# A decoder layer's quantised feed-forward in two token halves, with a scaled fp16 high/low input and conv taps read from PSUM

## The diff under test

Feed-forward input (`FfnInput`, in `close_cross`): the codes are multiplied by their token's scale and kept as an fp16 high part (ScalarE) and an fp16 low part (VectorE); both are transposed and copied into `xsT`. The diagonal matmuls and `rep` are gone from this stage, and the weight's scale goes into new conv taps `m.taps`. In `feed_forward` the first product sums high and low part over a half of the tokens (1025 columns, with one neighbour of the other half) into three banks; there are 16 units (half, tile). ScalarE applies the middle tap and VectorE the left and the right tap, both straight from PSUM. GpSimd has neither tap additions nor scaling. The quantisation of the first half's two groups is put among the units of the second half. Scaling is all on VectorE and rounding on ScalarE.

```diff
 # FfnInput.tokens_dve, behind the rounding to rounded (unchanged)
+        nc.vector.tensor_scalar(self.rounded[:, b % 2], self.rounded[:, b % 2], MAGIC, QMAX, ALU.subtract,
+                                ALU.min).then_inc(self.integral, 1)
+    def tokens_low(self, dve, b):
         for t in range(4):
-            nc.vector.tensor_scalar(self.xq[:, 4 * b + t], self.rounded[:, b % 2, t], MAGIC, QMAX, ALU.subtract,
-                                    ALU.min).then_inc(self.xq_ready, 1)
-            last = nc.vector.tensor_scalar(self.diag[:, b % 2, t], m.ident, m.dequant[:, 0, 4 * b + t:4 * b + t + 1], None,
-                                           ALU.mult)
+            dve.wait_ge(self.xs_hi, 4 * b + t + 1)
+            last = nc.vector.scalar_tensor_tensor(out=self.xs[:, b % 2, 1, t], in0=self.rounded[:, b % 2, t],
+                                                  scalar=m.dequant[:, 0, 4 * b + t:4 * b + t + 1],
+                                                  in1=self.xs[:, b % 2, 0, t], op0=ALU.mult, op1=ALU.subtract)
 # FfnInput.tokens_pe
-        for s in range(8):  ... transposes of xq
-        for t in range(4):  ... matmuls ones_sq x diag
+        for part in range(2):
+            for s in range(8):
+                last = nc.tensor.transpose(self.bank16(2 * b + part)[:, P * s:P * s + P],
+                                           self.xs[:, b % 2, part, s % 4, P * (s // 4):P * (s // 4) + P], m.ident16)
 # FfnInput.tokens_act
-        nc.scalar.activation(m.xqT[:, :, here], self.bank16(b).rearrange(...), ACT.Copy).then_inc(self.xq_copied, 1)
-        nc.scalar.activation(m.rep[:, here], self.rep_ps(b), ACT.Copy).then_inc(self.rep_copied, 1)
+        for t in range(4):
+            nc.scalar.activation(self.xs[:, b % 2, 0, t], self.rounded[:, b % 2, t], ACT.Copy,
+                                 scale=m.dequant[:, 0, 4 * b + t:4 * b + t + 1]).then_inc(self.xs_hi, 1)
+        act.wait_ge(self.xs_T, b + 1)
+        for part in range(2):
+            nc.scalar.activation(m.xsT[:, part, :, here], self.bank16(2 * b + part).rearrange(...), ACT.Copy)
...
 # feed_forward, TensorE
+                def hidden(u):
+                    half, mt = units[u]
+                    if u >= 2:
+                        pe.wait_ge(right_done, u - 1)
+                    for c0, w in ((0, BANK), (BANK, BANK), (2 * BANK, 1)):
+                        at = first_token[half] + c0
+                        for k in range(KD):
+                            for part in range(2):
+                                last = nc.tensor.matmul(h_ps(u)[:, c0:c0 + w], m.w1T[:, k, P * mt:P * mt + P],
+                                                        xsT[:, part, k, at:at + w], ...)
+                for u in range(2 * HT):
+                    hidden(u)
+                    # u == HT+2: turn(0)   HT+3: repeat(0)   HT+4: turn(1)   HT+5: repeat(1)
+                outputs(0); outputs(1); turn(2); turn(3); repeat(2); repeat(3); outputs(2); outputs(3)
 # ScalarE
+                def centre(u):
+                    nc.scalar.activation(a[:, mt, here], h_ps(u)[:, at:at + HALF_S], ACT.Identity,
+                                         scale=m.taps[:, mt, 1:2], bias=m.conv_b[:, mt:mt + 1]).then_inc(centre_done, 1)
+                def silu(u): ...  # Silu and Abs as before, 1024 columns
+                def integers(b):
+                    nc.scalar.activation(a[:, :, here], a[:, :, here], ACT.Copy, bias=MAGIC).then_inc(a_rounded, 1)
+                    nc.scalar.activation(aq[:, :, here], a[:, :, here], ACT.Copy, bias=-MAGIC).then_inc(aq_ready, 1)
+                for u in range(2 * HT):
+                    centre(u)
+                    if u:
+                        silu(u - 1)
+                    # u == HT+3: copy_rep(0)   HT+5: integers(0), copy_rep(1)
+                silu(2 * HT - 1); integers(1); copy_rep(2); copy_rep(3); integers(2); integers(3)
 # VectorE
+                def taps(u):
+                    nc.vector.scalar_tensor_tensor(out=a[:, mt, lo:hi], in0=h_ps(u)[:, lo - 1 - h0:hi - 1 - h0],
+                                                   scalar=m.taps[:, mt, 0:1], in1=a[:, mt, lo:hi],
+                                                   op0=ALU.mult, op1=ALU.add).then_inc(left_done, 1)
+                    ...  # the same with h_ps(u)[:, lo + 1 - h0:hi + 1 - h0] and taps[:, mt, 2:3], then right_done
+                def quantise(b):
+                    nc.vector.tensor_tensor(a[:, :, here], a[:, :, here], spread_rep(b, HT), ALU.mult).then_inc(scaled, 1)
+                for u in range(2 * HT):
+                    taps(u)
+                    # u == HT+2: token_scales(0)   HT+4: token_scales(1)
+                    if u >= 2:
+                        biggest(u - 2)
+                    # u == HT+3: quantise(0)   HT+5: quantise(1)
+                biggest(2 * HT - 2); biggest(2 * HT - 1); stats(0); token_scales(2); token_scales(3)
+                stats(1); apply(0); quantise(2); quantise(3); apply(1); stats(2); apply(2); stats(3); apply(3)
```

More of the change, by code:

```diff
@@ L1356, in __init__ @@
         self.rounded_up = sem("x_rounded_up")
[L1357 to L1362, removed]
+        self.integral = sem("x_integral")
+        self.xs_hi, self.xs_lo = sem("xs_hi"), sem("xs_lo")
+        self.xs_T = sem("xs_T")
+        self.xs_copied = sem("xs_copied")
+        self.taps_ready = sem("taps_ready")
         self.tot_ps = m.psum[:, 4, 0:2]
@@ L1405, in weights_dve @@
         dve.wait_ge(self.mean_set, 2)
+        dve.wait_ge(self.conv_in, 16)
+        nc.vector.tensor_scalar(m.taps[:, :, :], m.conv_w[:, :, :], m.w_mean[:, 0:1], 1.0 / WS, ALU.mult,
+                                ALU.mult).then_inc(self.taps_ready, 1)
         for i in range(2):
@@ L1449, in tokens_dve @@
-        last.then_inc(self.diag_ready, 1)
+        dve.wait_ge(self.rounded_up, 4 * b + 4)
+        nc.vector.tensor_scalar(self.rounded[:, b % 2], self.rounded[:, b % 2], MAGIC, QMAX, ALU.subtract,
+                                ALU.min).then_inc(self.integral, 1)
+    def tokens_low(self, dve, b):
+        nc, m = self.nc, self.m
+        if b >= 2:
+            dve.wait_ge(self.xs_T, b - 1)
+        for t in range(4):
+            dve.wait_ge(self.xs_hi, 4 * b + t + 1)
+            last = nc.vector.scalar_tensor_tensor(out=self.xs[:, b % 2, 1, t], in0=self.rounded[:, b % 2, t],
+                                                  scalar=m.dequant[:, 0, 4 * b + t:4 * b + t + 1],
+                                                  in1=self.xs[:, b % 2, 0, t], op0=ALU.mult, op1=ALU.subtract)
+        last.then_inc(self.xs_lo, 1)
@@ L1451, in tokens_pe @@
     def tokens_pe(self, pe, b):
         nc, m = self.nc, self.m
-        pe.wait_ge(self.xq_ready, 4 * b + 4)
+        pe.wait_ge(self.xs_lo, b + 1)
         pe.wait_ge(self.copied, 4)
         if b >= 2:
[L1456 to L1467, removed]
+            pe.wait_ge(self.xs_copied, 2 * (b - 1))
+        for part in range(2):
+            for s in range(8):
+                last = nc.tensor.transpose(self.bank16(2 * b + part)[:, P * s:P * s + P],
+                                           self.xs[:, b % 2, part, s % 4, P * (s // 4):P * (s // 4) + P], m.ident16)
@@ L1469, in tokens_act @@
+        last.then_inc(self.xs_T, 1)
     def tokens_act(self, act, b):
         nc, m, here = self.nc, self.m, slice(BANK * b, BANK * b + BANK)
-        act.wait_ge(self.xq_T, b + 1)
-        nc.scalar.activation(m.xqT[:, :, here], self.bank16(b).rearrange("p (k q) -> p k q", k=KD), ACT.Copy).then_inc(self.xq_copied, 1)
-        act.wait_ge(self.rep_ready, b + 1)
-        nc.scalar.activation(m.rep[:, here], self.rep_ps(b), ACT.Copy).then_inc(self.rep_copied, 1)
+        act.wait_ge(self.integral, b + 1)
@@ new lines, in tokens_act @@
+        if b >= 2:
+            act.wait_ge(self.xs_T, b - 1)
+        for t in range(4):
[3 more added lines that the diff above has]
+        for part in range(2):
+            nc.scalar.activation(m.xsT[:, part, :, here], self.bank16(2 * b + part).rearrange("p (k q) -> p k q", k=KD),
+                                 ACT.Copy).then_inc(self.xs_copied, 1)
@@ L1591, in feed_forward @@
         diag = sb("diag", [P, 2, 4, P], F32)
-        h = sb("hidden", [P, 2, S + 2], F32)
         a = sb("act", [P, HT, S], F32)
         top = sb("top", [P, S], F32)
+        size = sb("size", [P, 2, S // 2], F32)
         aq = sb("aq", [P, HT, S], F16)
+        rep = sb("rep", [P, S], F32)
         y = sb("ffn_y", [P, TOK, D], F32)
         n = Norm(nc, ctx, y, 3)
-        product, size = [y[:].rearrange("p t c -> p (t c)")[:, S * i:S * i + S] for i in range(2)]
         amax_set, clip_set, recip_set, quant_set, dequant_set = (sem(s) for s in (
             "amax_set", "clip_set", "recip_set", "quant_set", "dequant_set"))
-        amax, quant, dequant, xqT, rep = m.amax, m.quant, m.dequant, m.xqT, m.rep
+        amax, quant, dequant, xsT = m.amax, m.quant, m.dequant, m.xsT
         diag_ready = sem("diag_ready")
```

(179 more changed lines are left out.)

36 lines of the change are left out of this document (10 added, 26 removed).

## What the kernel has to compute

```python
def act_quant(x):
    scale = 127.0 / jnp.clip(jnp.max(jnp.abs(x), axis=-1, keepdims=True), 1e-05)
    return jnp.clip(jnp.round(x * scale), -128, 127) / scale
def weight_quant(w):
    scale = 1.0 / jnp.clip(jnp.mean(jnp.abs(w)), 1e-05)
    return jnp.clip(jnp.round(w * scale), -1, 1) / scale
def bit_linear(x, w):            # x + (act_quant(x) - x), w + (weight_quant(w) - w)
    return jnp.einsum('bsd,hd->bsh', xq, wq)
h = bit_linear(x, w1)                              # 2048 x 256 -> 2048 x 1024
h = depthwise_conv1d(h.transpose(0, 2, 1), conv_w, conv_b)   # 3 taps along the tokens
h = jax.nn.silu(h.transpose(0, 2, 1))
y = bit_linear(h, w2)                              # 2048 x 1024 -> 2048 x 256
x = _layernorm(x + y)
```

## Baseline

| | us |
|---|---|
| median of 3 executions | 1501.64 |
| the profiled execution's own time | 1504.01 |
| its span | 1502.2 |
| PE busy | 1197.3 (80%) |
| DVE (VectorE) busy | 1017.9 (68%) |
| ACT (ScalarE) busy | 718.9 (48%) |
| POOL (GpSimd) busy | 582.8 (39%) |

### Its profile

How to read it: one execution, slowest core, us unless ns; L and a number is a source line. 1 busy time by engine, 2 the same in 40 slices (tenths; PEclk the granted TensorE clock), 3 DMA queues, 4 the chain that set the end, 5 groups by cost and what they waited for, 6 DMA issues and landing times. The chain is left out here.

```text
span 1502.2 us, 24093 instructions
## 1 busy us (share of the span) xinstructions
PE 1197.3 (80%) x9170; PEld 588.8 (39%) x9170; DVE 1017.9 (68%) x2067; ACT 718.9 (48%) x1430; POOL 582.8 (39%) x287
## 2 busy tenths in 40 slices
PE   6778899898898778889899999898989991574134
PEld 3422333333332455344444444444444431461023
DVE  6698788788883284667475757575756415886787
ACT  3145677777777531133344444444444552218732
POOL 8000000000000040056666676767675893505734
PEclk9779999999999967899999999999999995786566
DMA  3700020020000331611304040404040006300001
GB/s 102 187 17 1 2 46 2 2 46 1 2 2 1 129 112 45 155 21 57 77 13 120 14 120 14 120 14 120 14 109 25 11 13 208 120 1 1 0 0 57
DMA packets 36378, 78.84 MB, mean 52 GB/s; under 512 B 6242, under 2 KB 16515, under 8 KB 35879
## 3 DMA queue, kind: packets, MB, share of 16 engines
q1 hardware_dynamic: 36070, 77.03, 18.7%
q0 software_dynamic: 192, 0.27, 0.3%
HBM read 49.09 MB, written 28.18 MB: 51 GB/s over the span
## 5 line engine op out<-in xcount | busy, mean ns | idle before, releaser
L1111 POOL TENSOR_TENSOR total<-total,xprobs 128x1410 f32<-128x1410 f32 (+12 forms) x160 | 397.3, 2483 | 240.9 <-ACT xprobs L1159 236.4
L1159 ACT ACTIVATE xprobs<-psum 128x193 f32<-128x193 f32 (+5 forms) x560 | 222.7, 428 | 342.2 <-PE psum L1313 190.3
L494 ACT ACTIVATE probs<-psum 128x512 f32<-128x512 f32 (+3 forms) x640 | 296.7, 537 | 149.6 <-PE psum L610 83.5
L513 DVE TENSOR_REDUCE mx<-psum 128x2 f32<-128x1024 f32 (+3 forms) x320 | 324.2, 1060 | 56.8 <-PE psum L556 33.1
L1199 DVE CUSTOM_DVE_ANT_0 xjunk<-psum,contraction_rows 128x512 f16<-128x512 f32 (+3 forms) x448 | 239.5, 584 | 89.3 <-PE psum L1263 52.2
L1290 PE MATMUL psum<-xprobs,v_st 128*64 128x193 f32 (+5 forms) x1120 | 183.4, 443 | 7.6 <-ACT xprobs L1159 7.3
L605 PE MATMUL psum<-contraction_rows 64*128 64x512 f16 (+3 forms) x640 | 171.8, 356 | 17.2 <-ACT probs L494 13.1
L1258 PE MATMUL psum<-KHL,QHH 128*128 128x512 f16 (+3 forms) x448 | 147.7, 350 | 26.2 <-DMA KM<-xdense_qk 15.9
L1308 PE MATMUL psum<-QHH,KHL 128*128 128x193 f16 (+5 forms) x560 | 166.2, 303 | 2.9 <-ACT xprobs L1159 2.4
L556 PE MATMUL psum<-contraction_rows 64*128 64x512 f16 (+3 forms) x640 | 145.5, 367 | 26.6 <-DVE mx L513 23.6
L1309 PE MATMUL psum<-contraction_rows,KM 128*128 128x193 f16 (+5 forms) x560 | 165.1, 299 | 0.0
(11 more groups left out here) (189 smaller groups left out, 1704.0 us busy)
## 6 DMA issues: line engine op xcount, KB each, us to landing
xdense_qk<-xdense SPq DMA_DIRECT2D x32, 400.2 KB, 4.1
QHH<-xdense_qk SPq DMA_DIRECT2D x16, 400.2 KB, 7.1
KHL<-xdense_qk SPq DMA_DIRECT2D x16, 400.2 KB, 7.1
contraction_rows<-dense_qk SPq DMA_DIRECT2D x48, 128.0 KB
at<-att_x SPq DMA_DIRECT2D x3, 2048.0 KB, 8.5
att_x<-att SPq DMA_DIRECT2D x8, 448.0 KB, 2.5
contraction_rows<-xdense_qk SPq DMA_DIRECT2D x8, 400.2 KB, 10.1
KM<-xdense_qk SPq DMA_DIRECT2D x8, 400.2 KB, 11.5
```

What stands on the lines that cost most here:

```text
L494: nc.scalar.activation(probs[:, i % SETS, j, q0:], s_ps(n)[:, q0:], ACT.Exp, scale=1.0 / SELF_ONE).then_inc(exp_done, 1)
L513: nc.vector.tensor_reduce(mx[c][:, j:j + 2, t, i], pair(n)[:, :, 0:keys], AX, ALU.max).then_inc(aux_used, 1)
L1111: nc.gpsimd.tensor_tensor(total[0:rows, c, :, q0:n], total[0:rows, c, :, q0:n], probs[0:rows, i % SETS, :, q0:n], ALU.add).then_inc(sum_do ...
L1159: nc.scalar.activation(probs[0:rows, i % SETS, h, lo:hi], s_ps(n)[0:rows, 0:hi - lo], ACT.Exp, scale=1.0 / XONE).then_inc(exp_done, 1)
```

## Forecast, written ahead of the run

The prediction took GpSimd's addition as the longest link before, and priced changed units at 3.8 us, VectorE's share 3.66. Units +1, tail -12 and input +6 gave -5 us, so 1496 us; range 1486 to 1506 us.

## Timing with the edit

Run time went down by 0.58%.

The changed kernel takes 1494.85 us (median of 6 executions, 1487.96 to 1495.69), the one before 1501.59 us (median of 6, 1500.00 to 1503.64). The medians differ by 6.7 us. The ratio, 0.9942 with a 95% interval of 0.992 to 0.9965, is that of the means and stands for 8.7 us less: two of the six executions took about 1488.5 us and four about 1495. The profiled execution took 1489.14 us, its span is 1487.3 us.

A forecast was written before the change was run, and what follows sets the result against it.

The forecast's parts named there:

- No engine is full before; the chain with GpSimd's 6 us is what binds: Eight tiles before, 83.0 us: one chain whose longest link is GpSimd's addition, 5.97 us each; no engine full.
- sum per unit: VectorE's work in each of the sixteen changed units: two taps and a maximum, 1.22 us each, 3.66 us.
- VectorE at 3.66 us a unit paces the changed units: Changed units: VectorE needs 3.66 us each, ScalarE about 3.2, TensorE about 3.9 at the low clock.
- Units 84 us: Sixteen changed units with token scales, two scalings and waiting among them: about 84 us, as long as before.
- the 66 us named for the first two: Sixteen units at 3.8 us, plus 5 us filling and 3 us at the end: 66 us or a little more.
- the 3 us at the end: End of the units: 3 us for the last absolute value and maximum.
- the wait behind ScalarE's two passes: Among the units, VectorE waits about 3 us behind ScalarE's two rounding passes of 3.6 us each.
- Tail 56 us, 12 less: Tail behind the units, with half the quantisation in serial order: about 56 us, 12 less than before.
- Input +6 us: Input stage longer by casts, low parts, more transposes and a second copy: +6 us in the sum.
- Its two terms: Input stage: about 4 us in its last group, which has no cover, and some 2 us in earlier groups.
- The sum was -5 us: Whole kernel: units +1, tail -12, input +6 make -5 us, so 1496 us.
- The path named for a slower kernel: TensorE's low-clock products, about 4.3 us a unit, and VectorE's waits at both rounding passes stretch units to 95 us: 1507 us.

## Looking back

### Why the prediction was right, and which step was mis-sized

The main cause of the gain of 8.7 us is that VectorE no longer copies the first product from PSUM to SBUF with a multiplication by the token scale; GpSimd's addition, which the chain also loses, is the smaller part. Before, a tile of 2048 tokens went through a chain over four engines, and VectorE was busy for only 56.3 of 82.7 us. With GpSimd's addition alone given to VectorE, in the kernel before, VectorE was full (73.9 of 77.0 us) and the eight tiles lost 5.7 us. With the copy gone too, the tiles cut into 16 units (a tile over half of the tokens) and the quantisation kept out of them, they took 64.6 us, 18.1 us less than before, and the tail behind them 68.3 us, as before. One copy per unit put back into that kernel cost 18.2 us: 82.8 us, so the halves and the reads from PSUM gain nothing by themselves. No run leaves out the copy and keeps GpSimd's addition, so what the copy alone would be worth in the chain of before is not shown. Against the gain stand the longer input stage (+6.4 us) and the rounding on ScalarE: with it given back to VectorE, tiles and tail took 129.5 us, 4.0 us less than in the nearer of two profiles of the changed kernel.

Point by point:

- "No engine is full before; the chain with GpSimd's 6 us is what binds": shown, VectorE waited 22.4 us for it. But that link is worth only 5.7 us, since VectorE takes over as the bound. The prediction leaves the copy out of its sum per unit and does not name it as the gain.
- "VectorE at 3.66 us a unit paces the changed units": right, 3.65 us measured. The taps took 1.28 us, not 1.22, and the overlap of successive instructions made it up. Making half of the products left VectorE's 70.9 us and changed the units by 1.7 us only.
- "Units 84 us": 82.8, from errors that offset each other. The terms as written (16 units at 3.8 us, 8 us at the ends, 15.8 us of quantisation and waiting) make 84.6 us; the 66 us named for the first two belong to 3.66 us a unit. In the trace the fill took 5.0 us as priced, the 3 us at the end did not arise, as VectorE did not wait behind the last tap, and the wait behind ScalarE's two passes was 5.2 us instead of 3.
- "Tail 56 us, 12 less": this is the mis-sized term. It was 52.6 and 50.5 us in two profiles, 16 to 18 less. The sum priced 32 outputs at 6.4 us, twice, from a row of before at a granted clock of 0.56. Those of the second token group took 5.33 us in the first profile and 3.67 us in the second, and those of the last group, shown below, 3.67 us in both, where the clock was 1.00. That is 3.8 and 5.5 us too much. Only the third group's, which the prediction did not count, took 6.34 and 5.84 us, and with its LayerNorm they ended about as late as the last group's. The scalings and passes, 18.8 us against 19, and the other pieces were close; only the end behind the last group's outputs was dearer, 9.8 and 9.3 us against 8.4.
- "Input +6 us": 6.4, and 7.1 when the low part was taken out. Its two terms were split wrongly: in the last group, rounding to first product took 8.4 us against 5.8, so 2.6 us and not 4; the earlier groups gave the other 3.8 us. VectorE had 3.2 us more work in the stage and waited 2.5 us for ScalarE's casts; how the 3.8 us divide between these is not shown.
- The sum was -5 us (1496 us, where the median came to 1494.85); the three stages gave -9.2 and the ratio stands for -8.7, and the tail is nearly all of the difference. The path named for a slower kernel, TensorE's products at the low clock at about 4.3 us a unit, did not arise: TensorE is granted the high clock (1.00) from 1365 to 1394.5 us, where its 512-column products took 0.38 us at the median. The first unit, at a granted clock of 0.50, took 3.67 us, so 4.3 was also too high a price.

```profile
1473.86 3.67 PE L1689 MATMUL psum<-w2T,aq 128*128 128x256 f16 x32 [0.83 <-ACT aq L1743]
```

What the prediction did not see is that the placing of half of the quantisation among the units, the most visible part of the change, brings nothing. VectorE works almost without a gap there once the first unit has come, so each piece put in lengthens the units by as much as it shortens the tail. The 16 us missing in the tail were earned in the units. With the whole quantisation in the tail, the feed-forward took 132.9 us, against 135.4 and 133.5 in two profiles of the changed kernel. These differ among themselves mainly by TensorE's outputs: 32 of them took 5.33 us at a granted clock of 0.68 in one, and 3.67 us at 1.00 in the other, with the same program.

The Trainium skill, "VectorE: DVE Perf Modes", section "The perf-mode tier table", puts an fp32 `tensor_scalar` in SBUF at twice the rate of a `tensor_tensor`. The trace with the rounding on VectorE agrees: 2.29 us for 4096 columns against 4.42 for the scaling. So the scaling is the dear part of the quantisation on VectorE and the rounding the cheap one.

The same page, section "Why PSUM operands drop a tier", says that an fp32 operand in PSUM holds an instruction of VectorE at the single rate. The copy added to each unit agrees, with 1.22 us for 1024 columns, while the rounding of 1024 columns in SBUF took 0.69 us in the input stage.

### What to carry to other kernels

When a chain over several engines is broken, the next bound is the engine whose own busy time is largest: sum that engine's work per tile before choosing what to move to it. Here the tile's VectorE work fell from about 9.2 us (GpSimd's addition included) to 7.3 by not copying the products out of PSUM, and of the 18.1 us that the tiles lost, 5.7 came with GpSimd's addition moved alone. Putting tail work into the gaps of a loop pays only where the engine it needs has gaps. Before a difference of one or two microseconds is put down to a change, profile the same kernel twice: its two tails differed by 2.1 us here. And compare stages, not spans, when unchanged code ahead of the change ends up to 9 us apart from one execution to the next.

### What the runs showed of the hardware that was not expected

- A rounding in SBUF slows down beside GpSimd. Before, VectorE rounded 3072 columns four times: in 3.78 us at 1443.0 and 1479.3 us, while GpSimd multiplied in SBUF, and in 1.76 us at 1455.0 and 1465.9 us, while it did not.

```profile
L1779 DVE TENSOR_SCALAR act<-act x4: 1759/2769/3782, 1443.0 to 1479.3; 128x3072 f32<-128x3072 f32 x4
```

- GpSimd's addition of 2048 columns, before, took 4.50 us at the first tile, where VectorE did nothing, and 6.53 us at a later one, where VectorE was busy for 4.52 us of it. That VectorE's work is the reason is not tested by itself. The eight instances, and those two stretches:

```profile
L1637 POOL TENSOR_TENSOR act<-act,ffn_y x8: 4503/6584/6706, 1359.7 to 1418.2; 128x2048 f32<-128x2048 f32 x8
```

```profile
1359.66:1364.18 4.52, 0.00 (x0) 0.00 (x0) 0.00 (x0) 1.91 (x1) 4.50 (x1) 0.91 0.00 0
1382.42:1388.96 6.54, 3.59 (x8) 0.99 (x8) 4.52 (x5) 5.76 (x3) 6.53 (x1) 0.61 0.01 3
```

- The same 32 output matmuls took 3.67 us at a granted clock of 1.00, and 5.33 us where it was 0.68, in two executions of one kernel. Ahead of both TensorE was mostly idle: busy for 2.14 of 5.75 us before those of 3.67 us and for 1.75 of 5.7 us before those of 5.33 us. Over the whole tail the mean clock was 0.76 in the profile with the 5.33 us, and 0.65 in one with 3.67 us and the quantisation all in the tail: a stage's mean does not tell at which clock the matmuls on the chain ran.
